# Filler matmuls at three places in the opening of a two-layer transformer kernel

### Which function is being tuned?

```python
def _L0_attn_ref(z, wq, wk, wv, fcq_w, fcq_b, fck_w, fck_b, fcv_w, fcv_b, fco_w, fco_b):
    q = z @ wq @ fcq_w + fcq_b
    k = z @ wk @ fck_w + fck_b
    v = z @ wv @ fcv_w + fcv_b          # 16 heads of 64
    scores = jnp.einsum('bihd,bjhd->bhij', q, k) / scale
    attn = jax.nn.softmax(scores, axis=-1)
    out = jnp.einsum('bhij,bjhd->bihd', attn, v).reshape(b, n, N_HEAD * D_V)
    return out @ fco_w + fco_b

x = x + _L0_attn_ref(_layernorm(x), ...)
x = x + _L0_ffn_ref(_layernorm(x), ...)   # 8 experts, top 2
x = x + _L1_attn_ref(_layernorm(x), ...)
x = x + _L1_ffn_ref(_layernorm(x), ...)
```

### What does the change do?

A helper `keep_clocked_fast` issues n matmuls of 512 columns with `k_lead` on both sides. It is called with 3 at the end of the prologue, into the bank `tr[0]`, and with 4 ahead of the transposition of the first maximum and 6 behind the tenth look, both into `pv`. The filler behind each of the first eight looks is written by way of the helper and stays what it was. No result of a filler is read.

```diff
+def keep_clocked_fast(nc, k_lead, bank, n):
+    for _ in range(n):
+        nc.tensor.matmul(bank, k_lead[:, 0:P], k_lead[:, 0:BLK], start=True, stop=True)
@@ l0_prologue, tensor
             products(2)
             small_products()
+
+            pe.wait_ge(k_kept, 1)
+            keep_clocked_fast(nc, m.k_lead, tr[0][:, :], 3)
@@ look_at
                 if at < LOOKS0:
-                    nc.tensor.matmul(pv[:, :], m.k_lead[:, 0:P], m.k_lead[:, 0:BLK], start=True, stop=True)
+                    keep_clocked_fast(nc, m.k_lead, pv[:, :], 1)
@@ l0_attention, tensor
                 elif kind == "s":
                     look_at(g, x)
+                    if LOOKS0 * g + x == LOOKS_OPENING - 1:
+                        keep_clocked_fast(nc, m.k_lead, pv[:, :], 6)
                 elif kind == "m":
+                    if g == 0:
+                        keep_clocked_fast(nc, m.k_lead, pv[:, :], 4)
                     await_work((kind, g, x))
```

### What did one profiled run look like?

How to read it: one execution, slowest core, us unless ns; L and a number is a source line. 1 busy time by engine, 2 the same in 40 slices (tenths; PEclk the granted TensorE clock), 3 DMA queues, 4 the chain that set the end, 5 groups by cost and what they waited for, 6 DMA issues and landing times. The chain is left out here.

```text
span 545.0 us, 7665 instructions; the slowest of 8 cores (540.2 to 545.0 us)
## 1 busy us (share of the span) xinstructions
PE 503.2 (92%) x2890; PEld 279.2 (51%) x2890; DVE 346.9 (64%) x582; ACT 265.4 (49%) x373; POOL 269.8 (49%) x166
## 2 busy tenths in 40 slices
PE   3987989999999999999999999999787969898997
PEld 2644434444444444444444444367563635566697
DVE  3576686677776766766876767777574777640312
ACT  2523355554534545354475445447263844555743
POOL 0350967876686686668569669014352202232000
PEclk9876999999999999999999999999799989998999
DMA  7201001110100100101001005300000487640000
GB/s 206 85 10 40 2 1 40 42 38 3 40 2 3 39 2 3 39 2 41 2 2 40 3 2 145 103 0 1 1 1 5 76 165 165 127 155 2 1 0 11
DMA packets 12804, 22.38 MB, mean 41 GB/s; under 512 B 4831, under 2 KB 7968, under 8 KB 12640
## 3 DMA queue, kind: packets, MB, share of 16 engines
q1 hardware_dynamic: 12704, 21.89, 16.2%
q10 hardware_dynamic: 64, 0.02, 0.0%
HBM read 16.92 MB, written 0.25 MB: 32 GB/s over the span
## 5 line engine op out<-in xcount | busy, mean ns | idle before, releaser
L612 POOL TENSOR_TENSOR psum_k<-psum_k,prob 128x1024 f32<-128x1024 f32 x90 | 215.6, 2396 | 90.4 <-DVE psum_k L780 73.6
L752 DVE TENSOR_REDUCE mx<-look 128x2 f32<-128x1024 f32 x123 | 150.6, 1225 | 82.1 <-PE look L921 82.0
L654 ACT ACTIVATE prob<-lane 128x1024 f32<-128x1024 f32 x128 | 124.7, 1022 | 144.8 <-PE lane L948 102.2
L971 PE MATMUL pv<-prob,c_all 128*64 128x512 f32 x512 | 124.4, 605 | 0.0
L921 PE MATMUL look<-k_lead,q_lead 64*128 64x512 f32 x246 | 61.2, 494 | 6.6 <-DVE mx L752 6.6
L971 PEld LDWEIGHTS pv<-prob,c_all 128*64 128x64 f32 x512 | 30.9, 136 | 60.2 <-issue 43.7
L921 PEld LDWEIGHTS look<-k_lead,q_lead 64*128 64x128 f32 x246 | 23.5, 188 | 72.8 <-DVE mx L752 54.3
L948 PE MATMUL lane<-q_lead,step_lead 64*128 64x512 f32 x256 | 51.9, 401 | 0.0
L948 PE MATMUL lane<-q_lead,step_rest 64*128 64x512 f32 x256 | 51.3, 397 | 0.0
L948 PE MATMUL lane<-q_rest,step_lead 64*128 64x512 f32 x256 | 50.9, 394 | 0.0
L1406 POOL TENSOR_TENSOR hid_rest<-hid,hid_lead 128x512 fp32r<-128x512 f32 x16 | 20.6, 1286 | 46.7 <-ACT hid_lead L1352 46.7
(11 more groups left out here) (321 smaller groups left out, 718.9 us busy)
## 6 DMA issues: line engine op xcount, KB each, us to landing
w_all<-in_experts SPq DMA_DIRECT2D x9, 512.0 KB, 3.5
rb<-scratch_sums SPq DMA_DIRECT2D x14, 256.0 KB
whole<-in_experts SPq DMA_DIRECT2D x3, 512.0 KB, 3.5
kk<-k_head SPq DMA_DIRECT2D x3, 512.0 KB, 6.9
kk<-kr SPq DMA_DIRECT2D x1, 1536.0 KB, 13.5
cs<-in_cs SPq DMA_DIRECT2D x1, 1024.0 KB, 5.9
hidden<-in_hidden SPq DMA_DIRECT2D x1, 768.0 KB, 9.7
fkb<-in_fkb SPq DMA_DIRECT2D x1, 520.0 KB, 8.1
```

The lines of the kernel that those rows point to most:

```text
L612: nc.gpsimd.tensor_tensor(total, total, prob[kt][:, :, :], ALU.add).then_inc(summed, 1)
L654: nc.scalar.activation(prob[kt][:, :, :], lane[kt % 2][:, :, :], ACT.Exp, scale=D0 ** -0.5).then_inc(exp_done, 1)
L752: nc.vector.reduce_max(mx[g % 2][:, x % 2, :, x // 2], look_of(g, x)[:, :, :], AX.X).then_inc(look_read, 1)
L971: ins = nc.tensor.matmul(pv[D0 * h:D0 * (h + 1), :], m.c_all[:, kt, :], prob[kt][:, h, :], start=(kt == 0), stop=(kt == NT - 1))
```

### How fast was the old version?

| what | value |
|---|---|
| time, median of 3 runs | 550.19 us (545.88 to 551.14) |
| the profiled execution's own time | 546.75 us |
| span of its slowest core (core 2) | 545.0 us |
| spans of cores 0 to 7 | 540.4, 542.6, 545.0, 544.7, 543.7, 542.6, 540.2, 543.1 us |
| mean granted TensorE clock of cores 0 to 7 | 0.981, 0.975, 0.969, 0.972, 0.972, 0.975, 0.981, 0.974 |
| TensorE busy on core 2 | 503.2 us (92%) |
| VectorE, ScalarE, GpSimd busy on core 2 | 346.9, 265.4, 269.8 us |

### Did it help?

About level: a run takes 0.43% less time than it did.

The kernel with the fillers takes 545.73 us (median of 20 runs), against 547.47 us for the kernel before (20 runs, those of the table above among them). The ratio is 0.9957, with a 95% interval of 0.9938 to 0.9976: about 2.4 us, or 0.4%, faster. The ratio isn't the quotient of the two medians, since it leaves out the executions in which one die ran slower.

What follows compares the result with a forecast made beforehand. VectorE's maxima were taken to bound the opening's looks at full clock, TensorE at half. 1.3 + 1.5 - 0.2 = 2.6 us off the slowest core, plus under 1 us for the draw, gave 547.0 us, range 542.0 to 550.5.

Steps and rivals of the forecast that it cites:

- the looks are bound by TensorE at half clock and by VectorE at full clock: Opening: VectorE's maxima bound the looks while TensorE runs at full clock; at half clock TensorE bounds them.
- The first term: First query to transposition: three fillers keep the clock on some cores; 0 to 3.6 us gained, 1.3 us likeliest.
- The second term: Behind the transposition: ten fillers remove the second fall; five to seven pairs at full clock gain 1.5 us.
- The fillers' own cost: End of the prologue: added work may hold up the block's end; at most some tenths, 0.2 us in the sum.
- the slowest core sets the time: Opening: with three short fillers some cores still fall to half clock, and the slowest core sets the time.
- The draw of the runs: Whole kernel: the median before lies near the top of its three runs; under 1 us added to the gain.
- The strongest way to the other side: Opening: half-clock fillers hold up the eleventh look and first scores, prologue fillers the block; 552 us with unlucky late stretch.

### Why was the prediction right, and where a term of it was off?

The prediction was 547.0 us with a range of 542.0 to 550.5 us and "within 1%" as the likeliest outcome; the kernel took 545.73 us, 0.43% below the kernel before (interval 0.24 to 0.62%). The main cause of the gain is TensorE's clock in the opening. With the 13 new fillers cut from 512 to 2 columns each, at the same places, the time was 1.0034 of the kernel before (interval 1.0000 to 1.0067) instead of 0.9957, and every core ran the stretch behind the first transposition in 11.1 to 11.6 us instead of 9.3. So it is the work that the fillers give TensorE, not the added instructions or waits. Up to the last maximum of the first attention all of the opening's gain was kept (305.5 us before and 302.6 us after, counted from the last small product).

- **That the looks are bound by TensorE at half clock and by VectorE at full clock: right.** Between the first query and the transposition a core takes 12.6 us if it stays at 2.4 GHz and 15.3 to 16.7 us if it falls to 1.2 GHz, in every kernel run here whose cores knew only these two levels. From 24 to 32 us of the kernel before, a core at full clock had VectorE busy for 7.28 of 8 us, and one at half clock had TensorE busy for all 8 and VectorE for 5.35.
- **The first term, 1.3 us likeliest out of 0 to 3.6, since three fillers are short and some cores still fall: right in size, its reason not shown.** Six of eight cores took 12.6 us, against two before; the mean fell from 15.0 to 13.6 us, 1.4 us. That is one draw: two other kernels with the same three fillers had 13.1 and 12.6 us in the mean, while one with none there 15.4 us and one with narrow ones 15.0 us. Eight fillers instead of three brought all eight cores to 12.6 us, but so did three in one of these executions, and over four of them 25 of 28 cores. That three were too little work for the cores that fell is thus likely, not shown.
- **The second term, 1.5 us, since ten fillers meet the fall behind the transposition: right, and a little small.** Every core went from 11.1 to 11.6 us to 9.3 us: 1.9 us. With the six taken out and the four ahead of the transposition kept it was still 10.7 to 11.8 us.
- **The fillers' own cost, 0.2 us: 0.36 us.** It is paid once, between the last small product and the first query (1.40 us against 1.04 us), and the other engines started the next block later by as much (GpSimd's first instruction on core 2 came 1.36 us behind the last small product instead of 1.00). The four and the six cost nothing: 0.69 and 0.73 us of idle time are left behind them.
- **That the slowest core sets the time: right, but it was not the core that had been named.** The prediction thought of a core that falls at the start. In the profiled execution two cores did (542.7 and 542.2 us), but the slowest, at 543.6 us, had a clean opening and lost 4.0 us in layer 1's attention, where the clock fell behind a 1.7 us wait for a DMA (17.8 us for what another core did in 13.8 us). That wait was 0.8 to 0.9 us on every core before, and no core fell behind it. It was long with narrow fillers and an opening as slow as before, and short with eight fillers in the prologue and a fast opening, so that it doesn't come of the shorter opening; its cause stays open. Over the timed executions the mean core gained 2.5 us (542.9 to 540.4) and the slowest 1.8 us (545.6 to 543.8), out of the opening's 2.9 us. That the late falls took the rest is shown for the profiled execution alone.
- **The draw of the runs, under 1 us: mis-sized.** The three runs of before had a median of 550.19 us, near the top of them, and the prediction took off 0.6 us. With 20 runs the median was 547.47 us, 2.7 us lower. The term was thus 2.1 us too small. The forecast change, 2.6 us, was near the 2.4 us that the ratio gives, but the two medians lie only 1.7 us apart, 0.9 us less than forecast. The one miss made the forecast time too high and the other too low; that it came out only 1.3 us too high is in part luck.
- **The strongest way to the other side, a core at half clock whose six fillers hold up the eleventh look: it exists, but didn't come about.** With the whole change every core ran the six at full clock. With the four ahead of the transposition taken out, one of the four cores that can be read ran them wholly at half clock: they took 2.93 us instead of 1.65, and the stretch behind the transposition 11.4 us instead of 9.3.

The Trainium skill, page "TensorE: Matmul & The Clock Gate", section "What's actually happening", says that by default the array is throttled and that activity releases it. By that rule idle time filled with array work should keep the clock, and the runs agree, with 9.3 us for 512 columns against 11.1 us for 2. The same page, section "HAM oscillation — how this bites in real kernels", tells of a clock that falls while TensorE waits for a DMA, so that the next work starts at half rate. Here core 0 lost the clock just behind a wait of 1.68 us, and not in it: its granted clock was still 1.00 from 468.0 to 468.5 us and 0.51 in the next half microsecond. Core 2 kept the clock behind a wait of 1.69 us.

### What carries over to other kernels?

Fill an idle stretch of TensorE with real array work where the stretch behind it is bound by TensorE at half clock, and fill each such stretch, since one left empty can take the gain back: four fillers without the six behind them left 11.3 us where both gave 9.3. Read the clock on every core and in more than one execution: whether a core falls differs from core to core, and with three fillers it was two of eight cores in one execution and none in another. On eight cores the slowest sets the time, so that a fall in another stretch, which no filler covers, can hide part of the gain.

### What was not expected of the hardware?

A filler of 2 columns takes half as much of TensorE's time in the record as one of 512, for a 256th of the columns. Six of them took 0.83 us at full clock and 1.44 us at half clock; six of 512 columns took 1.65 us at full clock and 2.93 us at half. The busy row thus does not tell how many columns went through the array.

Idle time right ahead of a fall was short: with fillers of 2 columns the clock fell at the transposition behind 1.29 us, in the kernel before behind 1.63 us, and in layer 1's attention a core fell behind 1.68 us where another kept the clock behind 1.69 us.

In one execution, that with the six fillers and without the four, four cores ran the long steps up to beyond 200 us at a clock of 0.81, which is neither of the two levels. Windows of core 0 and core 2 of it:

```profile
core 0: us, PE busy (x) PEld busy (x) DVE busy (x) ACT busy (x) POOL busy (x), PEclk, DMA share, GB/s
...
100.00:200.00 100.00, 100.00 (x506) 46.20 (x504) 61.11 (x68) 43.82 (x51) 66.89 (x29) 0.81 0.09 22
...
core 2: us, PE busy (x) PEld busy (x) DVE busy (x) ACT busy (x) POOL busy (x), PEclk, DMA share, GB/s
...
100.00:200.00 100.00, 100.00 (x574) 46.06 (x572) 71.79 (x76) 48.86 (x58) 73.33 (x31) 1.00 0.06 17
```
